# New order and spread of the filling work, a shorter way to free the sums, and scatters of the last pair one at a time

**Profile.** How to read it: one execution, slowest core, us unless ns; L and a number is a source line. 1 busy time by engine, 2 the same in 40 slices (tenths; PEclk the granted TensorE clock), 3 DMA queues, 4 the chain that set the end, 5 groups by cost and what they waited for, 6 DMA issues and landing times. The chain is left out here.

```text
span 2042.5 us, 42093 instructions; the slowest of 8 cores (2022.7 to 2042.5 us)
## 1 busy us (share of the span) xinstructions
PE 1785.8 (87%) x14392; PEld 801.4 (39%) x14392; DVE 843.6 (41%) x1651; ACT 1364.8 (67%) x1441; POOL 195.2 (10%) x259
## 2 busy tenths in 40 slices
PE   1869999999998999999999988867349999999997
PEld 1542332333332333333332222222135666566664
DVE  4864455455455455445545435544602111211122
ACT  4668998999998998999998976655122333223330
POOL 0110000010000010000010000011111001110011
PEclk9989999999999999999999999887669999999999
DMA  9535457476566475465476592143556767657533
GB/s 263 147 71 84 80 87 109 79 107 92 89 90 100 81 103 104 78 108 93 77 112 109 112 214 83 53 115 104 165 201 195 229 204 184 188 171 226 152 47 47
DMA packets 87451, 252.94 MB, mean 124 GB/s; under 512 B 26689, under 2 KB 45250, under 8 KB 84546
## 3 DMA queue, kind: packets, MB, share of 16 engines
q0 software_dynamic: 48624, 115.26, 37.3%
q1 hardware_dynamic: 34864, 69.56, 10.8%
q10 hardware_dynamic: 3746, 65.28, 8.4%
HBM read 274.00 MB, written 116.93 MB: 191 GB/s over the span
## 5 line engine op out<-in xcount | busy, mean ns | idle before, releaser
L1163 ACT ACTIVATE arena<-PB,arena 128x1024 bf16<-128x1024 f32 x1024 | 1101.7, 1115 | 178.4 <-PE PB L1038 139.4
L1038 PE MATMUL PB<-arena 64*128 64x512 bf16 x2048 | 407.1, 393 | 43.7 <-ACT arena L1163 38.6
L1055 PE MATMUL PB<-arena 128*64 128x512 bf16 x2048 | 411.9, 409 | 6.2 <-DVE arena L1198 6.0
L1038 PEld LDWEIGHTS PB<-arena 64*128 64x128 bf16 x2048 | 103.0, 93 | 401.6 <-issue 401.0
L399 PE MATMUL PB<-arena 128*64 128x512 bf16 x1536 | 239.3, 389 | 22.7 <-DVE arena L447 13.9
L1514 PE MATMUL PB<-arena 128*128 128x288 bf16 x2048 | 253.8, 287 | 0.8 <-ACT arena L1463 0.8
L1585 DVE TENSOR_TENSOR arena<-arena,PB 128x512 f32<-128x512 f32 (+1 forms) x80 | 55.0, 688 | 434.5 <-PE PB L1542 412.5
L1489 ACT ACTIVATE arena<-PB,arena 128x288 bf16<-128x288 f32 x256 | 128.3, 501 | 146.1 <-PE PB L1514 145.7
L1542 PE MATMUL PB<-arena 128*128 128x512 bf16 x1024 | 224.6, 379 | 0.0
L1514 PEld LDWEIGHTS PB<-arena 128*128 128x128 bf16 x2048 | 200.5, 98 | 54.8 <-issue 3.9
L1055 PEld LDWEIGHTS PB<-arena 128*64 128x64 bf16 x2048 | 109.9, 107 | 230.7 <-issue 230.5
(11 more groups left out here) (134 smaller groups left out, 1186.6 us busy)
## 6 DMA issues: line engine op xcount, KB each, us to landing
w1h<-w1t POOLq DMA_DIRECT2D x64, 512.0 KB, 6.3
w2h<-w2t POOLq DMA_DIRECT2D x64, 512.0 KB, 6.3
arena<-w2h ACTq DMA_DIRECT2D x8, 4096.0 KB, 18.0
arena<-w1h ACTq DMA_DIRECT2D x7, 4096.0 KB, 13.7
arena<-x_roll SPq DMA_DIRECT2D x48, 512.0 KB, 9.4
arena<-arena SPq DMA_DIRECT2D x168, 64.0 KB, 3.7
xbuf<-blank POOLq DMA_DIRECT2D x8, 1290.0 KB, 12.1
arena<-xbuf SPq DMA_DIRECT2D x8, 1032.0 KB, 17.7
```

Source lines behind the costliest of these rows:

```text
L1038: r = e.matmul(pb[(n % 2) * 2 + hp], a_kT[p % 2][hp * 64:(hp + 1) * 64, js * 128:(js + 1) * 128], a_qT[p % 2][hp * 64:(hp + 1) * 64, qc * ...
L1055: r = e.matmul(pb[4][hp * 64:(hp + 1) * 64, :], a_v[p // 2 % 2][:, v0:v0 + 64], a_p[n % NP][:, hp * 512:(hp + 1) * 512], start=(js == 0), ...
L1163: e.activation(out=a_p[n % NP], in_=PB[:, (n % 2) * 1024:(n % 2 + 1) * 1024], func=AF.Exp, bias=s_bias[:, p:p + 1]).then_inc(S["exp"], 1)
```

**Starting point.**

| | before |
|---|---|
| median of the runs | 2047.44 us (2047.03 to 2290.99, 3 runs) |
| profiled execution, its own time | 2044.36 us |
| its span, slowest core (1) | 2042.5 us |
| spans of the 8 cores | 2022.7 to 2042.5 us |
| PE, ACT, DVE, POOL busy | 87%, 67%, 41%, 10% of the span |
| first and last scores of the attention | at 146.5 and 1428.4 us |
| pairs 0 to 6 | about 156 us each |
| last pair, with its stalls | about 188 us |

**Task.**

```python
q, k, v = heads(layernorm(x) @ Wq), heads(... @ Wk), heads(... @ Wv)   # 16 heads of 64
q, k = rotary(q) * 64 ** -0.5, rotary(k)
kt = einsum('bhnd,hde->bhne', k, W_bilinear)
attn = softmax(einsum('bhid,bhjd->bhij', q, kt), axis=-1)
x = x + einsum('bhij,bhjd->bhid', attn, v) @ Wo
xt = layernorm(x)
w, idx = top_k(xt @ Wg.T + bg, 2); w = softmax(w)
h = relu(xt @ W1[e].T + b1[e]); y = h @ W2[e].T + b2[e]     # e in idx
x = x + sum_over_the_two(w * y)
```

**Modification.** The units of pairs 1 to 7 come in another order: the projections of the values ("v") that stood between the keys' units now mostly come after them, between the norms and the two last small units ("t", "z"). `spread` counts a step's own work differently, gives nothing to a step without room, and no piece to the last two steps of a pair; pieces of the last pair begin at step 21 instead of 18, and its list holds more empty pieces ("w"). The weights of the values are loaded and scaled later than those of queries and keys. The four partial sums in the PSUM bank are laid out differently: VectorE frees the bank by one copy and one addition of 64 partitions, instead of four copies of 32 and one addition of 128, and three more copies inside SBUF follow before the reciprocals. In the last pair each scatter waits until the one ahead of it has landed, except in the last of four groups. The first load of w1 (4 MB) is issued behind four stores of the residual rather than ahead of them.

```diff
             v = [("v", v0 + c) for c in range(8 if q < 7 else 0)]
-            yield from (("q", 0), ("q", 1), ("s", 0), ("q", 2), ("s", 1), ("b", 0), ("q", 3),
-                        ("s", 2), ("b", 1), ("k", 0), ("s", 3), ("b", 2), ("k", 1), ("r", 0),
-                        ("b", 3))
-            for c in range(2, 8):
-                yield from v[c - 2:c - 1]
-                if c == 3:
+            yield from (("q", 0), ("q", 1), ("q", 2), ("s", 0), ("q", 3), ("s", 1), ("b", 0),
+                        ("k", 0), ("s", 2), ("b", 1), ("k", 1), ("s", 3), ("b", 2))
+            for c in range(2, 6):
+                yield "k", c
+                yield "r", c - 2
+                if c == 2:
+                    yield "b", 3
+                yield from v[c // 2 - 1:c // 2] if c % 2 else ()
+                if c == 4:
                     yield "n", 2
-                if c == 5:
-                    yield "n", 0
-                yield "k", c
-                yield "r", c - 1
-            yield from v[6:8] if q < 7 else (("w", 8),)
-            yield "r", 7
-            yield "w", 7
-            yield "n", 1
-            yield "w", 5
-            yield "t", 0
-            yield "w", 6
-            yield "z", 0
+            yield from (("n", 0), ("k", 6), ("r", 4), ("k", 7), ("r", 5))
+
+            for rest in ((("r", 6),), (("r", 7),), (), (("n", 1),), (("t", 0),), (("z", 0),)):
+                yield from (v.pop(2),) if len(v) > 2 else (("w", 5),)
+                yield from rest
...
                 yield from (("l", n + 6), ("w", 3), ("l", n + 7), ("e", m), ("e", m + 1), o[3],
-                            ("e", m + 2), ("e", m + 3), ("a", m), ("a", m + 1), ("w", 4), ("x", m),
-                            ("a", m + 2), ("a", m + 3))
+                            ("e", m + 2), ("e", m + 3), ("a", m), ("a", m + 1), o[4],
+                            ("a", m + 2), ("a", m + 3), ("w", 3), ("x", m))
                 if c:
                     yield "p", c - 1
-                yield from (("x", m + 1), ("w", 2), ("g", m), ("x", m + 2), ("w", 2),
-                            ("g", m + 1), o[4], ("x", m + 3), o[5], ("g", m + 2), o[6],
-                            ("g", m + 3), o[7])
+                yield from (("x", m + 1), ("w", 2), ("g", m), o[5], ("x", m + 2), ("w", 3),
+                            ("g", m + 1), o[6], ("x", m + 3), ("w", 3), ("g", m + 2), o[7],
+                            ("g", m + 3))
             yield "p", 2
...
-        FILLED = [off for off in range(6, 128) if off % 32 not in (1, 2)]
+        FILLED = [off for off in range(6, 126) if off % 32 not in (1, 2)]
         WORK = {"b": 2.0, "n": 2.0, "t": 2.5, "z": 1.5, "w": 1.0, "r": 0.5, "s": 0.5}
-        FILLED_END = [off for off in range(18, 128) if off % 32 not in (1, 2, 3)]
+        FILLED_END = [off for off in range(21, 128) if off % 32 not in (1, 2, 3)]
         COST = {"o": 1.0, "l": 1.0, "x": 0.7, "g": 0.4, "w": 1.0, "p": 2.0, "e": 0.2, "a": 0.2}
...
                 e.tensor_tensor(out=w3, in0=w3, in1=gam, op=ALU.mult).then_inc(S["wsc"], 1)
+
+        def values_weights_dve(e, q):
             g = group_of(q)
...
                 for hp in range(2):
-                    part = (2 * hp + k % 2) * 32
+                    part = (2 * (k % 2) + hp) * 32
                     r = e.matmul(pb[5][part:part + 32, :], c_ones128b[:, 0:32],
...
             ks = [k for k in values_at(128 + off)]
-            return 1.5 + len(ks) + 0.5 * (len(ks) > 0) + 2.0 * sum(k % 4 == 3 for k in ks)
+            return 2.0 + len(ks) + 0.2 * (len(ks) > 0) + 2.2 * sum(k % 4 == 3 for k in ks)
...
             for off in FILLED:
-                room += min(max(0.0, level - own_work(off)), 2.2)
-                while fill and room > 0.0:
+                free = min(level - own_work(off), 2.5)
+                room += max(free, 0.0)
+                while fill and room > 0.4 and free > 0.0:
                     steps[off].append(fill.pop(0))
...
-
-                e.tensor_copy(a_rec[0:32, :], pb[5][32:64, :])
-                r = e.tensor_copy(a_rec[32:64, :], pb[5][0:32, :])
-                if c < 31:
-                    e.tensor_copy(a_rec[64:96, :], pb[5][96:128, :])
-                    r = e.tensor_copy(a_rec[96:128, :], pb[5][64:96, :])
-                else:
-                    e.wait_ge(S["aex"], 2)
-                r.then_inc(S["sx"], 1)
+                e.tensor_copy(a_rec[64:128, :], pb[5][0:64, :]).then_inc(S["sx"], 1)
                 e.wait_ge(S["sx"], c + 1)
-                e.tensor_tensor(out=a_rec, in0=a_rec, in1=pb[5], op=ALU.add).then_inc(S["sev"], 1)
+                e.tensor_tensor(out=a_rec[64:128, :], in0=a_rec[64:128, :], in1=pb[5][64:128, :],
+                                op=ALU.add).then_inc(S["sev"], 1)
                 return
             part = slice((k - 1) * 128, k * 128)
-            e.wait_ge(S["sev"], c + 1)
+            if k == 1:
+
+                e.wait_ge(S["sev"], c + 1)
+                e.tensor_copy(a_rec[0:32, :], a_rec[64:96, :])
+                e.tensor_copy(a_rec[32:64, :], a_rec[64:96, :]).then_inc(S["sy"], 1)
+                e.wait_ge(S["sy"], 2 * c + 1)
+                e.tensor_copy(a_rec[64:96, :], a_rec[96:128, :]).then_inc(S["sy"], 1)
+            e.wait_ge(S["sy"], 2 * c + 2)
             if k == 4:
+
                 if c < 31:
...
                 else:
-                    e.wait_ge(S["aex"], 3)
+                    e.wait_ge(S["aex"], 1)
             e.reciprocal(a_rec[:, part], a_rec[:, part]).then_inc(S["rec"], 1)
...
                     c = n // 32 - 1
+                    if off == 20:
+                        values_weights_dve(e, p + 1)
                     if c >= 0 and n % 32 in divide_at(c):
...
                     S[f"rx{m}"], 16)
-
-            e.wait_ge(S["av"], 7 * 128)
-            e.wait_ge(S["aol"], 16 * 7)
-            e.wait_ge(S["rx5"], 16)
-            e.wait_ge(S["cast"], 16 * 16 * NEXP)
-            e.dma_start(out=f_w1[0], in_=w1h[0]).then_inc(S["wa1"], 16)
             for m in range(16):
+                if m == 4:
+
+
+                    e.wait_ge(S["av"], 7 * 128)
+                    e.wait_ge(S["cast"], 16 * 16 * NEXP)
+                    e.dma_start(out=f_w1[0], in_=w1h[0]).then_inc(S["wa1"], 16)
                 emptied(e, 8, "l", 2 * m + 1)
...
                     for k in range(2):
+                        if g < 3 and m:
+
+                            e.wait_ge(S["sc"], 16 * (2 * m + k))
                         e.indirect_dma_start(
...
                 weights_pool(e, 0)
+                values_weights_pool(e, 0)
                 e.dma_start(out=c_wg, in_=wgt[:]).then_inc(S["cwg"], 16)
...
                         cast_pool(e, q - 2, 108, 128)
+                    values_weights_pool(e, q)
                 cast_pool(e, 6, 0, 128)
```

More of the change, by code:

```diff
@@ L931, in begin_dve @@
                     weights_dve(e, 0)
+                    values_weights_dve(e, 0)
                     e.wait_ge(S["wbt"], 16)
@@ L1011, in weights_pool, with values_weights_pool @@
                             "(d p) f -> p d f", p=128)).then_inc(S["wk"], 16)
+        def values_weights_pool(e, q):
             g = group_of(q)
@@ L1172, in attn_act @@
             e.wait_ge(S["quo"], 31)
[L1173 to L1176, removed]
             e.activation(out=a_av, in_=pb[4], func=AF.Copy).then_inc(S["aex"], 1)
```

**Forecast.** The prediction took a coupled TensorE-ScalarE loop as the bound up to about 1,240 us, then scatter bursts stalling all engines in the last pair. It summed 16 + 4 + 11 + 2 - 6 = 27 us off, 2047 to 2020, range 2000 to 2040.

**Effect.** Faster: a run takes 1.5% less time than it did.

The change makes the kernel faster by 1.5%: the ratio of its time to the time of before is 0.9854, with a 95% interval of 0.9825 to 0.9883. Measured again in a later session it is 0.9867 (0.9826 to 0.9908). The profiled execution takes 2016.01 us (before 2044.36), its cores 2003.6 to 2014.2 us (before 2022.7 to 2042.5). The plain medians, 2099.01 us of four executions and 2151.49 us of four of before, contain two executions each in which cores of a die (cores 0 to 3 or 4 to 7) ran at a lower clock and which took 8 to 12% longer; ratios and stage times leave them out, and 0.9854 of 2047.2 us is 2017 us.

What follows compares the result with a forecast made beforehand.

Steps and rivals of the forecast that it cites:

- one scatter at a time, 2 x 8.2 us, all of it on the path, and nothing for it at the end: Last pair, first groups of scatters: serial scatters remove the burst in which all engines stand still, about 16 us.
- the strongest way to the other side: Serial scatters leave the third group unfinished, delaying the experts' part; new order starves ScalarE 3 us per pair: about 2,060 us.
- 6 us for other causes (later start, longer last division): End of last pair: later start and extra empty pieces leave units behind the last step, division lengthens: 6 us back.
- a fifth of the waits for scores, 11 us, and 2 for the sums: Seven pairs: order and spread fill a fifth of ScalarE's 57.4 us, 11 us; freeing sums in two operations gives 2.
- later start of the last pair's pieces hides a wait of 4.6 us: Last pair: starting pieces three steps later hides the 4.6 us wait for the attention output, counted as 4 us.

**Why the total came near while its terms did not.**

The forecast was 2020 us within 2000 to 2040, 27 us off. The measured ratio to the time before, 0.9854, makes it 2017 us, 30 us off; the plain median of the four executions, 2099 us, lies outside the range. That 2017 is so near to 2020 is luck: terms that were too large and too small met.

**The main cause** of the measured gain is that the first seven pairs of heads run with fewer waits of ScalarE for scores: they took 1034.7 us and now take 1010.0. With the order of the filling work and its spread over the steps put back, the kernel took 0.9954 of the time before, against 0.9854; with the order alone put back, 0.9919. So order and spread carry about 20 of the 30 us, the order somewhat more than half of it. ScalarE's waits for scores in 1,000 us of this stage fell from 52.6 us in the median of the 8 cores to 23.7; they were 50.8 with both put back and 43.7 with the order alone.

**Step "one scatter at a time, 2 x 8.2 us, all of it on the path, and nothing for it at the end": this failed.** Eight scatters that left back to back had come with stalls of about 8 us, in which ScalarE, VectorE and TensorE of a core all stood still. The stalls do go with the bursts: with all scatters back to back again they came back, up to 7.6 us in ScalarE and 10.1 in VectorE, on one die of two. But they were not all on the path: cores with and without them in that same execution differ by 7 us in the last pair and 8 in the span (10 and 12 us in the kernel before). How the rest of two stalls of 8 us is made up was not traced; what is shown is that the length of the idle time is not its price. And the serial scatters took 11 us back at the end, so that with all scatters back to back the kernel took 0.983 of the time before, which cannot be told from 0.9854. The trace of the kernel before already shows the stalls on cores 0 to 3 only, and the prediction had read them on one core.

**What the prediction had named as the strongest way to the other side happened in part.** It said that serial scatters might hold back the last group. They do: the 16 scatters of the second and third groups follow one another about 5 us apart, from 1371.5 us on, past the time at which the last group is ready (1436.1), and it leaves at 1448.2. About 10 of these 12 us are one scatter that took 14.4 us beside the 4 MB load of w2. From the last exponential to the last group of scatters the time grew from 50.7 to 64.3 us. The sum had counted nothing for the chain and 6 us for other causes (later start, longer last division); those cost 3, since with the scatters back to back this end takes 53.5 us where nothing stalls. With the waits kept in the first two groups alone the kernel took 0.9791 of the time before, about 13 us less than the change as made.

**Step "a fifth of the waits for scores, 11 us, and 2 for the sums": mis-sized.** The mechanism was right, the seven pairs gave 25 us. More than half of ScalarE's waits for scores went. The loop of TensorE and ScalarE was taken to have hardly any room left, since TensorE was busy 946 of 1,000 us on core 1; there it rose to 963, and ScalarE from 923 to 954. The sums were put at 2 us, from one wait of 6.0 us; with the five operations put back the kernel took 0.9892, 5 to 8 us more, and the pairs 9 us more. The bank was held for five operations of about 0.69 us, now for two, and the three copies that follow read SBUF and take 0.42 to 0.44 us each. With the old order and spread the new sums are worth at most 2 us in the pairs (1033.0 against 1034.7 us), so their 9 us come only together with the new order and spread.

**Step "later start of the last pair's pieces hides a wait of 4.6 us": right in direction, about half of its size.** The wait of TensorE for the attention output or the weights of the output projection was 4.1 us in the median of the 8 cores and is about 2. With order, start and load of w1 of the last pair put back the kernel took 0.9912, 9 us more, with a last pair of 231.2 us against 223.2. The prediction gave no value to the order and to the load.

Added up by the medians of the marks: 25 from the seven pairs, 13 from the last pair (8 from its own order, start and load; the rest goes with the stalls on the die that had them), 14 given back at the end and 3 more behind it. That is 21 us, and the median core's span fell by 20 (2031.4 to 2011.9). The slowest core's span fell by 28, since the slowest core of the kernel before was one of those with stalls and a last pair of 242.6 us; its own span fell by 31.

**What stays open** is what the stalls are. "remote" says only that the releaser is not in this core's records. In the kernel before, ScalarE and VectorE of core 1 both start again at 1348.7 us, both with an operation that reads what TensorE wrote, and TensorE's matmuls had ended at 1342. A busy DMA queue alone does not explain it: between 1335 and 1350 us core 6 of the same execution had the scatters' queue busy 89% of the 16 engines' time, and core 1 62%, and core 6 did not stall. The spans of the kernel before suggest that the die that stalls goes with the chip: cores 4 to 7 were the longer ones in all 12 executions on one chip, cores 0 to 3 in all eight on another. No run here isolates it. Open too is what the serial scatters would cost if none of them met the load of w2, and what the later load of the values' weights does by itself.

**What to carry to other kernels.**

When two engines pass work back and forth with little slack, place the filling work by what the engine already has to do in each step, and put off work that nobody waits for (here the values' projections) until the work with a chain behind it is out; more than half of the waits that looked like the engines' limit were a matter of placing (52.6 to 23.7 us in 1,000). A wait that serializes transfers has to be checked against the time at which the last one is needed, and against a large load that one of them may meet: spread them where there is time, let them go together where someone waits. And a stall that all engines share can be worth less than its length (two of 8 us: 8 to 12 us of the span here); compare cores with and without it before giving it a price.

**What the runs showed of the hardware.**

- Back-to-back scatters (8 indirect DMAs of 128 rows, 1.2 us apart) stalled VectorE for 4 to 10 us and ScalarE for 2 to 8 on one die at a time, cores 0 to 3 in one execution and 4 to 7 in two others, never on both. With each scatter of the first three groups waiting for the one ahead, no core of six profiled executions showed it between 1200 and 1500 us.
- In such a burst a load of 512 KB took 12.9 us to land on core 1 of the kernel before, against 4.1 us in a stretch without scatters; on core 6, which did not stall, it took 16.8.
- The 32 scatters of core 6 landed in 4.0 us in the median, but one took 14.4 beside a load of 4 MB that ended at about the same time (1389.09 + 14.4 = 1403.5 and 1386.02 + 17.6 = 1403.6 us; the next scatter left at 1404.23). The Trainium skill, "DMA: Bandwidth & Descriptors", section "Queues, rings and completion order", says that the semaphore increment of a DMA lands only after every earlier write of that DMA engine, across its queues. The trace agrees: the small transfer was reported done only at the end of the large one, issued 3 us ahead of it on another queue, and on five more cores of the changed kernel the two landings lie within 0.2 us of each other. That the two share the 16 engines may play a part; no run separates it.
